# One core: a two-layer recurrent and mixture-of-experts kernel, with its norm batches reordered, sends without staging, and rows asked for ahead of two barriers

## The diff under test

In layer 0 the moments of groups 4 to 7 are taken after the scales of the second batch instead of before, the third batch's scales come ahead of the first choice of experts, and the order on TensorE and ScalarE follows. The decay matrices' exponentials, cuts and additions stand two groups earlier, and the expert tables on VectorE are made around the last group's division. In layer 1 the rows and their tags live in one array, from which the sends go directly, with slots read in place; the staging copies and their waits are gone, and GpSimd's loop is unrolled. ScalarE squares the last group's result at the head of its body instead of after the projections' copies. SyncE waits for the sends itself and asks for the first rows ahead of barriers 1 and 4; of layer 0's first weights, those of one tile are asked for ahead of the barrier instead of four. Two fills of constants are moved.

```diff
-        XN = sb("XN", [P, NT, D])
+        XN_ROWS = sb("XN_ROWS", [P, NT, ROW])
+        XN, TAG = XN_ROWS[:, :, 0:D], XN_ROWS[:, :, D:ROW]
...
-        SC = some(1, "staged0 staged1 slots_staged sent0 sent1")
+        SC = some(1, "sent0 sent1")
...
-            def stage(g, par, use, first=False):
-                if not first:
-                    hold(sp, (sc.sent0, sc.sent1)[par], n * use)
-                sp.dma_start(STAGE[par][:, :, 0:D], grp(src, g)).then_inc((sc.staged0, sc.staged1)[par], 16)
-
-            def both(g, par, use):
-                load(g + ahead, (par + ahead) % 2, use)
...
+        def sp_recurrence(sp):
+
+            def load(i, par, use):
+                hold(sp, RW.turned, i + 1)
+                sp.dma_start(R_XS[par], grp(XN, i)).then_inc((RW.xs_in0, RW.xs_in1)[par], 16)
+            for i in range(2):
+                load(i, i, 0)
+            rounds(sp, 2, G - 2, load)
...
+        def load_rows(sp, la, t, q):
+
+            at = t if la else sp.value_load(TR[0:1, bass.ds(t, 1)], min_val=0, max_val=E * REGION_TILES + E - 1)
+            sp.dma_start(F_D[q], disp[la].rearrange("(t h p) d -> p (t h) d", h=HALVES, p=P)
+                         [:, bass.ds(at * HALVES, HALVES), :]).then_inc(rows_in[q], 16)
...
-            for t in range(WB):
-                load(t, t, 0, True)
             tile_rounds(sp, WB, TILES[la], load)
...
-                if not first:
-                    hold(pool, sent[par], use * 16 * GT * c)
-                pool.tensor_copy(POS_ST[par][:, 0:c, :], POS[:, 0:c, bass.ds(g * GT, GT)]).then_inc(s.slots_staged, 1)
-                pool.tensor_copy(STAGE[par][:, :, D:ROW], grp(TAG, g)).then_inc(s.slots_staged, 1)
-                hold(pool, s.slots_staged, 2 * g + 2)
-                hold(pool, (s.staged0, s.staged1)[par], 16 * (use + 1))
-                for j in range(GT):
-                    for i in range(c):
-                        pool.indirect_dma_start(
-                            out=disp[la], out_offset=bass.IndirectOffsetOnAxis(ap=POS_ST[par][:, i, j:j + 1], axis=0),
-                            in_=STAGE[par][:, j, :], in_offset=None).then_inc(sent[par], 16)
...
                     stage(g + 1)
-                if 6 <= g < 14:
-                    cut_heads(range(2 * (g - 6), 2 * (g - 5)))
+                if 4 <= g < 12:
...
                     logits(g + LEAD)
             turn(0)
-            turn(1)
             pe.wait_ge(cols_kept, 1)
             logits(0)
+            turn(1)
+            turn(2)
+            logits(1)
             pe.wait_ge(wa_in, WA_PARAMS)
             project(0)
-            logits(1)
-            for g in range(2, LEAD):
-                turn(g)
-                logits(g)
+            logits(2)
+            turn(3)
+            logits(3)
             for g in range(G):
...
-                if 4 <= g < 12:
-                    decays(range(2 * (g - 4), 2 * (g - 3)))
+                if 2 <= g < 10:
...
             normalize(1)
+            normalize(2)
             keep_turned(1)
-            normalize(2)
+            keep_turned(2)
             keep_logits(0)
             root(2)
-            exps(0, 0)
-            keep_turned(2)
             keep_logits(1)
             normalize(3)
+            exps(0, 0)
             keep_turned(3)
             keep_logits(2)
             normalize(4)
...
             def body(g, par, use, has=(1, 1, 1, 1)):
+                if has[1]:
+                    squares(g - 1, 1 - par)
                 if has[2]:
                     keep_kvr(g + 1, 1 - par)
                 if has[1]:
-                    squares(g - 1, 1 - par)
                     roots(g - 1)
                 if has[0]:
...
-            def tiles():
-
-                n, tef = TILES[0], TEF[:, 0:TILES[0]]
+            def begins():
+
                 step(v.tensor_tensor(D_TH, D_ALL.unsqueeze(2).to_broadcast([P, E, THR]),
                                      ITHR[:].unsqueeze(1).to_broadcast([P, E, THR]), ALU.is_gt))
                 step(v.tensor_reduce(CNT[:, 1, :], D_TH, AX.X, ALU.add))
                 step(v.tensor_tensor_scan(CNT[:, 2, :], ONES[:, 0:E], CNT[:, 1, :], 0.0, ALU.mult, ALU.add))
-                v.tensor_scalar(CNT[:, 3, :], CNT[:, 1, :], -1.0, float(REGION_TILES), ALU.mult, ALU.add)
+                step(v.tensor_scalar(CNT[:, 3, :], CNT[:, 1, :], -1.0, float(REGION_TILES), ALU.mult, ALU.add))
+
+            def tiles():
+
+                n, tef = TILES[0], TEF[:, 0:TILES[0]]
...
+                if g == G - 1:
+                    begins()
                 divide(g)
+                if g == G - 1:
+                    tiles()
...
-                if g == G - 2:
-                    tiles()
-                if 10 <= g < 14:
-                    for h in range(4 * (g - 10), 4 * (g - 9)):
+                if 8 <= g < 12:
+                    for h in range(4 * (g - 8), 4 * (g - 7)):
                         v.wait_ge(toep_cut, h + 1)
                         v.scalar_tensor_tensor(out=TOEP[:, h, 0:P], in0=IDENT[:], scalar=TU[:, h:h + 1],
                                                in1=TOEP[:, h, 0:P], op0=ALU.mult, op1=ALU.add)
-            batch(0)
+            stats(0).then_inc(N0.ln_steps, 1)
             variances(0)
             v.wait_ge(consts_made, 1)
             v.tensor_scalar(IE, IE8[:], float(2 * E), None, ALU.add).then_inc(N0.tile_steps, 1)
-            batch(1)
+            stats(1)
             scales(0)
+            stats(2).then_inc(N0.ln_steps, 1)
             variances(1)
-            batch(2)
+            stats(3)
             scales(1)
+            for g in range(4, 7):
+                stats(g)
+            stats(7).then_inc(N0.ln_steps, 1)
             variances(2)
+            scales(2)
             v.wait_ge(N0.tile_steps, 1)
...
             choose(0)
             count(0)
-            scales(2)
             phi(0, 0)
...
+            chosen = [inputs(t, t, 0) for t in range(2)]
             for t in range(2):
-                out_bias(inputs(t, t, 0), t, t)
+                out_bias(chosen[t], t, t)
...
             sp.wait_ge(counts_made, 2)
-            for t in range(WB):
+            for s in (D0.sent0, D0.sent1):
+                sp.wait_ge(s, 16 * GT * G // 2)
+            load_rows(sp, 0, 0, 0)
+            first_weights(sp, 0, 0)
+            load_rows(sp, 0, 1, 1)
+            barrier(sp, 1)
+            first_weights(sp, 0, 1)
+            for t in range(2, WB):
+                load_rows(sp, 0, t, t)
                 first_weights(sp, 0, t)
...
-            sp_attention_loads(sp, 1, R_XS, (RW.xs_in0, RW.xs_in1), RW.turned, XN, 2)
+            sp_recurrence(sp)
             sp.wait_ge(RW.chunk_steps, 4 * (G - 1))
             sp.wait_ge(tiles_made, 1)
             for t in range(WB):
                 first_weights(sp, 1, t)
+            for s in (SC.sent0, SC.sent1):
+                sp.wait_ge(s, G // 2 * 16 * GT * CHOICES[1])
+            for t in range(WB):
+                load_rows(sp, 1, t, t)
             barrier(sp, 4)
...
+            made(pool.memset(TAIL, 0.0))
...
             pool.memset(ZERO4[:], 0.0).then_inc(consts_made, 1)
-            made(pool.memset(EMPTY, 0.0))
-            made(pool.memset(TAIL, 0.0))
             made(pool.iota(TAIL[:, :, :, D], [[SLOT, E], [1, 2]], base=NO_TOKEN + P * FILL, channel_multiplier=2,
                            allow_small_or_imprecise_dtypes=True))
+            pool.wait_ge(rows_zeroed, 2)
             pool.iota(EMPTY.rearrange("p (r w) -> p r w", w=ROW)[:, :, D], [[1, FILL]], base=NO_TOKEN,
...
-            pool_send(pool, 1, kv_products)
+
+            def send(g):
+                for tile in range(g * GT, (g + 1) * GT):
+                    for i in range(CHOICES[1]):
+                        pool.indirect_dma_start(
+                            out=disp[1], out_offset=bass.IndirectOffsetOnAxis(ap=POS[:, i, tile:tile + 1], axis=0),
+                            in_=XN_ROWS[:, tile, :], in_offset=None).then_inc(rows_sent[g % 2], 16)
+            rows_sent = (SC.sent0, SC.sent1)
+            kv_products(0, 0)
+            for g in range(G):
+                if g + 1 < G:
+                    kv_products(g + 1, (g + 1) % 2)
+                if g == 0:
+                    pool.wait_ge(slots_made, 1)
+                send(g)
+            for par in range(2):
+                pool.wait_ge(rows_sent[par], G // 2 * 16 * GT * CHOICES[1])
...
         def _(v):
             v.memset(ROWS, 0.0).then_inc(rows_zeroed, 1)
+            v.memset(EMPTY, 0.0).then_inc(rows_zeroed, 1)
```

More of the change, by code:

```diff
@@ L119, in program @@
         ITILE = sb("ITILE", [P, MAXT])
-        TAG = sb("TAG", [P, NT, 2])
         DST = sb("DST", [P, WB, HALVES], U32)
@@ L338, in program @@
         STAGE = [sb(f"STAGE{i}", [P, GT, ROW]) for i in range(2)]
-        POS_ST = [sb(f"POS_ST{i}", [P, 2, GT], U32) for i in range(2)]
         def load_b2(sp, la):
@@ L386, in first_weights, with load @@
             load_result(sp, la, e, t)
```

(29 more changed lines are left out.)

## The program it belongs to

```python
# x: 32 sequences of 256 tokens, 128 features, float32; 8,192 tokens in all
# Layer 0
n = layernorm(x)
Q, K, V = n @ Wq, n @ Wk, n @ Wv                              # 16 heads of 8, no softmax
Qf, Kf = elu(Q) + 1, elu(K) + 1
s = (Qf @ (Kf^T V)) / (Qf @ sum(Kf) + 1e-6) @ Wo              # per sequence and head
e = argmax(n @ centroids.T)                                   # one of 8 experts per token
y = n + relu((layernorm(n) * ln_g[e] + ln_b[e]) @ W1[e] + b1[e]) @ W2[e] + b2[e]
x = x + s * silu(y)
# Layer 1
n = layernorm(x)
d = shift(n) - n                                              # shift by one token
r, k, v = (n + d * maa_i) @ w_i.T                             # i = r, k, v; 16 heads of 8
g = silu((n + d * maa_g) @ w_g.T)
y[t] = sum over j < t of (r[t] . k[j]) * w**(t - j - 1) * v[j] + u * (r[t] . k[t]) * v[t]
s = (groupnorm(y) * ln_g + ln_b) * g @ w_o.T
a, b = the two best of n @ gate_w + gate_b; p = softmax of the two
f = p_a * ffn_a(n) + p_b * ffn_b(n)                           # ffn: gelu(n @ w1 + b1) @ w2 + b2
x = x + s * silu(f)
```

## Baseline

| | |
|---|---|
| median of 3 runs | 1087.01 us (1086.47 to 1088.29) |
| the profiled execution's own time | 1081.98 us |
| its span | 1080.2 us |
| busy: TensorE, VectorE, GpSimd, ScalarE | 867.6, 712.7, 575.6, 458.2 us |
| recurrence, 510 to 725 us (215.0 us): TensorE, VectorE, GpSimd busy | 202.67, 201.88, 176.07 us |
| start, 0 to 37.2 us: TensorE, VectorE, ScalarE, GpSimd busy | 14.70, 18.90, 16.82, 9.28 us |
| DMA: moved, mean | 142.86 MB, 132 GB/s |

### Its profile

The page is one execution under the profiler, slowest core; times in us unless marked ns, Lnnn a source line. Parts: engine busy times, 40 slices in busy tenths (PEclk is TensorE's granted clock), DMA queues, the critical chain, the costliest instruction groups (busy, mean ns, idle before and its releaser), DMA issues.

```text
span 1080.2 us, 21146 instructions
## 1 busy us (share of the span) xinstructions
PE 867.6 (80%) x5592; PEld 788.8 (73%) x5592; DVE 712.7 (66%) x1863; ACT 458.2 (42%) x960; POOL 575.6 (53%) x582
## 2 busy tenths in 40 slices
PE   3788985999994059579999999994999999999800
PEld 2677874989994049368888888883999999999800
DVE  5588695444441598899999999994344444444358
ACT  4467631444442374214343444442444444444355
POOL 3257574345553751256787888874355555555500
PEclk9899997999998555689999999997999999999955
DMA  7901014667771310111121111133566777776478
GB/s 200 404 31 36 26 46 147 168 201 215 210 209 56 107 39 1 59 40 40 60 69 54 64 59 64 44 96 101 166 208 209 211 216 210 210 210 200 133 214 258
DMA packets 174839, 142.86 MB, mean 132 GB/s; under 512 B 14638, under 2 KB 150540, under 8 KB 173516
## 3 DMA queue, kind: packets, MB, share of 16 engines
q1 hardware_dynamic: 161612, 115.13, 36.2%
q0 software_dynamic: 13184, 27.22, 7.3%
HBM read 90.80 MB, written 43.11 MB: 124 GB/s over the span
## 4 chain that ended last, share of the span: by engine, by line
PE 44%; POOL 17%; DVE 16%; issue 12%; DMA 4%; ACT 3%; POOLq 2%; DVEq 1%; SPq 0%; ACTq 0%
PE PS L750 17%; PE PS L740 17%; POOL disp L430 9%; POOL XN L1910 5%; PE PS L731 2%; PE PS L647 2%; DMA ybuf<-ARENA,DST 2%; POOLq L250 1%; POOL disp L518 1%; PE PS L583 1%; DVE ARENA L1669 1%; DMA ARENA<-ybuf 1%; DVE ARENA L1158 1%; DVE ARENA L1289 1%; DVE ARENA L1302 1%
## 5 line engine op out<-in xcount | busy, mean ns | idle before, releaser
L450 POOL DMA_INDIRECT ybuf<-ARENA,DST x220 | 212.9, 968 | 233.5 <-DVE ARENA L1595 197.7
L1019 ACT ACTIVATE ARENA<-PS,ARENA 128x256 f32<-128x256 f32 x440 | 172.3, 474 | 250.3 <-PE PS L740 213.2
L750 PEld LDWEIGHTS PS<-XN,ARENA 128*128 128x128 f32 x1760 | 213.5, 192 | 5.8
L750 PE MATMUL PS<-XN,ARENA 128*128 128x128 f32 x1760 | 214.2, 275 | 0.0
L740 PE MATMUL PS<-ARENA,XN 128*128 128x256 f32 x880 | 210.9, 383 | 2.6 <-DVE ARENA L1576 1.2
L740 PEld LDWEIGHTS PS<-ARENA,XN 128*128 128x128 f32 x880 | 160.2, 192 | 21.7 <-issue 2.5
L811 PE MATMUL PS<-XN,TOEP 128*128 128x256 f32 x512 | 154.7, 384 | 6.5 <-DVE ARENA L1685 6.5
L430 POOL DMA_INDIRECT disp<-STAGE,POS_ST x128 | 128.9, 1007 | 51.1 <-issue 36.0
L1910 POOL TENSOR_TENSOR XN<-ARENA 128x1024 f32<-128x1024 f32 x48 | 93.7, 1984 | 52.7 <-ACT ARENA L1066 52.2
L812 PEld LDWEIGHTS PS<-XN,TOEP 128*128 128x128 f32 x512 | 98.1, 192 | 13.6
L518 POOL DMA_INDIRECT disp<-STAGE,POS x64 | 64.1, 1002 | 73.9 <-DVE POS L1251 57.3
(11 more groups left out here) (237 smaller groups left out, 1465.5 us busy)
## 6 DMA issues: line engine op xcount, KB each, us to landing
XN<-in_L_ffn_w SPq DMA_DIRECT2D x142, 256.0 KB
XN<-in_L_ffn_W SPq DMA_DIRECT2D x78, 256.0 KB
ARENA<-disp SPq DMA_DIRECT2D x110, 130.0 KB, 2.6
disp<-XN SPq DMA_DIRECT2D x10, 1040.0 KB, 15.4
ARENA<-ybuf SPq DMA_DIRECT2D x32, 256.0 KB, 4.4
X<-in_L_attn_x SPq DMA_DIRECT2D x16, 256.0 KB, 4.0
ARENA<-ybuf SPq DMA_DIRECT2D x8, 512.0 KB, 4.1
ARENA<-XN SPq DMA_DIRECT2D x16, 256.0 KB, 2.3
```

Of the source, the lines that this page charges most:

```text
L450: pool.indirect_dma_start(out=ybuf, out_offset=bass.IndirectOffsetOnAxis(ap=DST[:, q, h:h + 1], axis=0), in_=F_Y[q % 2][:, h, :], in_offse ...
L750: last = pe.matmul(PS[:, 6 + par, h * D:(h + 1) * D], F_H[par][:, c, h * P:(h + 1) * P], F_W2[q][:, c, :], start=(c == 0), stop=(c == FC - 1))
L1019: last = nc.scalar.activation(F_H[par][:, c, :], PS[:, 2 + 2 * par + c // 2, (c % 2) * SLOT:(c % 2 + 1) * SLOT], func, bias=F_PAR[par][:, ...
```

## Expected

The prediction took the time as five stages between barriers, each judged by what ends it. Savings of 8 + 1 + 3.5 + 3.5 + 13 = 29 us took 1087 to 1058 us, range 1046 to 1071.

## Timing with the edit

New time over old: 0.9741, so faster.

The changed kernel took 1059.12 us (median of 4 runs, 1058.19 to 1059.88) against 1087.10 us (1086.47 to 1088.29) in the same comparison, a ratio of 0.9741 (0.9724 to 0.9758). The forecast was 1058 us. The two profiled executions are closer, with spans of 1080.2 and 1058.1 us: before's profiled execution took 1081.98 us while its others, in all comparisons, took 1081.1 to 1088.7 us, the later ones at mean granted clocks of 0.897 down to 0.886, so the traces account for 22.1 of the 28.0 us, and the rest lies in executions of which there is no trace.

A forecast was written before the change was run, and what follows sets the result against it.

The forecast's parts named there:

- The start: Layer 0's attention loop: moments of groups 4 to 7 leave VectorE's first stretch, loop starts 8 us earlier and passes it on.
- the 19 of the forecast: At the start, group 3's scales reach ScalarE near 19 us instead of 31.
- One microsecond from moving decay cuts out of GpSimd's tail: End of the attention loop: two pairs of decay cuts leave GpSimd's tail, saving 1 us.
- Rows ahead of barrier 1: First barrier: rows asked for ahead are there when it opens, saving 4.5 us; later weights 1 to 3 take back 1.
- the late weights: After barrier 1: weights 1 to 3 come later, which takes back 1 us.
- Rows ahead of barrier 4: Fourth barrier: the rows' 4.36 us, behind a bias load, go the same way, saving 3.5 us.
- The recurrence: Layer 1's recurrence: 11 us from the loop and 2 us in the tail's two sends, 13 us.
- the 11 us forecast for the loop: Recurrence loop: 16.4 us a group instead of 17.2, so 0.8 for each of 14 groups.
- GpSimd's staging and VectorE's wait for squares: Recurrence, per group: GpSimd waits 0.95 us for staging, copies 0.3; VectorE waits 0.95 for squares, which the reorder removes.
- the next limit: Recurrence without staging: VectorE limits next, busy 201.88 of 215 us or 16.2 a group; 16.4 expected.

## Looking back

### Why the prediction was right in its total, and where its terms missed

The forecast was 1058 us, the kernel took 1059.12 against 1087.10. The main cause is three savings, each shown by putting its part back while the changed kernel took 1059.28 us: the old order at the start gave 1069.92 us (10.6 more), the first rows asked for after the two barriers, with all first weights ahead of barrier 1, gave 1069.10 us (9.8 more), and the old recurrence, with staging and late squares, gave 1068.23 us (9.0 more). The three sum to 29.4 us against a measured 28.0, but the first two went past the state before: the loop's second projection began at 39.09 us instead of before's 37.17, and the last send ahead of barrier 1 took 5.06 us to land instead of 3.67. In the traces of before and changed the start gave 9.0 us, the recurrence with barrier 4 gave 11.7, and layer 0's experts behind barrier 1 gave 1.4.

- **The start, forecast 8 us: borne out.** The argument was that VectorE's moments of later groups and a late scaling held groups 1 to 3, and that the attention loop would pass an earlier start on. ScalarE normalized group 3 from 19.07 us on instead of 30.85, near the 19 of the forecast. The second projection began 9.0 us earlier (28.20 instead of 37.17), and GpSimd reached the first barrier 8.5 us earlier (169.85 instead of 178.32). With the old order put back that barrier came at 179.54 us.
- **One microsecond from moving decay cuts out of GpSimd's tail: not seen.** From the second projection to the drain (GpSimd's last stretch ahead of the barrier) it took 141.15 us before and 141.65 after. One microsecond can't be told there: five traces with the changed kernel's code up to that barrier took 138.91 to 142.44 us, the two shortest at a granted TensorE clock of 0.95, the others at 0.93 and 0.94.
- **Rows ahead of barrier 1, forecast 4.5 less 1: mis-sized.** Drain to drain the stage fell by 1.4 us. The entry did gain: from the end of the drain to the first expert matmuls it took 2.6 us (175.15 to 177.74) instead of 5.2 (183.62 to 188.81). But TensorE then ran at a granted clock of 0.50, the lower of its two levels (1.2 GHz), for the first eight matmuls and 0.67 in the next stretch, where before it had 0.63 and then 1.00; those eight took 3.75 us instead of 2.95, and the next eight 2.57 instead of 1.73, 1.6 us together. The windows of the changed kernel and then of the one before (stretch, its length, busy us of TensorE and the weight loads, VectorE, ScalarE, GpSimd, then granted clock, DMA share, GB/s):

```profile
177.70:181.50 3.80, 3.76 (x10) 2.92 (x11) 1.30 (x7) 0.00 (x0) 0.00 (x0) 0.50 0.88 254
181.50:184.50 3.00, 3.00 (x12) 2.54 (x12) 0.72 (x5) 1.57 (x4) 0.00 (x0) 0.67 0.86 237
```
```profile
188.80:191.75 2.95, 2.95 (x11) 2.38 (x11) 1.17 (x6) 0.00 (x0) 0.00 (x0) 0.63 0.36 90
191.75:193.60 1.85, 1.85 (x12) 1.58 (x10) 0.00 (x0) 1.57 (x4) 0.00 (x0) 1.00 0.35 55
```

  The Trainium skill, "TensorE: Matmul & The Clock Gate", "What's actually happening", says that "the default state is throttled, and activity releases the throttle". The trace agrees: 0.50 behind the wait, 1.00 once matmuls had run. What TensorE did ahead of the entry differs too: before, it worked on the last group during the drain and then stood idle for 6.54 us, in the changed kernel for 12.03 us, as the last column of its first transposes behind the barrier shows (before, then changed):

```profile
187.27 0.69 PE L731 MATMUL PS<-IDENT,ARENA 128*128 128x128 f32 x2 [6.54 <-DMA ARENA<-disp]
```
```profile
175.74 1.09 PE L678 MATMUL PS<-IDENT,ARENA 128*128 128x128 f32 x4 [12.03 <-DVEq L1485]
```

  So the earlier rows do not bear all of that loss: with the rows asked for after the barrier the first eight matmuls ran at 0.50 as well, and the sixteen took 5.35 us, against 6.32 in the changed kernel and 4.68 before. The sum had counted only the late weights as a loss, and that loss isn't seen: from the end of the sixteen to the next drain it took 147.77 us (184.48 to 332.25) instead of 148.39 (193.70 to 342.09). Fewer weights ahead of the barrier rather helped: the last send landed in 2.29 us instead of 3.67.
- **Rows ahead of barrier 4, forecast 3.5 us: a little low.** With the rows asked for after the barrier, recurrence and barrier took 4.7 us longer (298.07 instead of 293.39).
- **The recurrence, forecast 13 us: mis-sized, it gave 7 to 9.** In the two traces recurrence and barrier 4 fell by 11.7 us, of which 4.7 are the rows; with staging and late squares both put back the whole took 9.0 us more. Of the 11 us forecast for the loop, 5.7 came: from the second pass of the mixes to the last it took 253.86 us (439.43 to 693.29) instead of 259.51 (450.29 to 709.80). The argument that GpSimd's staging and VectorE's wait for squares stood side by side held: with either put back a group took 17.47 or 17.29 us, with both 17.28, so neither part alone would have quickened the loop. The step that failed is the next limit, 16.4 us a group from VectorE's busy time of 16.2. The group takes 16.84. VectorE was busy 206.43 of 215 us in the changed kernel, 16.2 a group, as forecast, but so was TensorE, at 206.98, which the forecast left out though it was as busy as VectorE in the kernel before (202.67 and 201.88 us). The two wait for each other in turn, here in the 11 groups of 508 to 693 us:

```profile
L737 PE MATMUL PS<-WT,ARENA 128*128 128x128 f32 x264 | 32.3, 279 | 6.3 <-DVE ARENA L1622 6.3
```
```profile
L1638 DVE TENSOR_TENSOR ARENA<-PS,ARENA 128x1024 f32<-128x1024 f32 x22 | 26.8, 1220 | 5.4 <-PE PS L759 5.4
```

  TensorE's projections wait for VectorE's mixes and VectorE's products for TensorE's decay products, some 0.5 us a group each. The chain of waits runs as a ring through VectorE, TensorE and ScalarE and closes only every 16.8 us; busy time says nothing of it.
- **Why the total came out close.** That was luck in part. The terms sum to 29 us, and the two traces differ by 22.1 us. The rest of the measured 28.0 us is that before's profiled execution, 1081.98 us, was 5.1 us under the median of its runs, while that of the changed kernel was 0.8 over. The mean granted clock points the same way: of seven later executions of the kernel before on one chip, that at 0.897 took 1081.08 us, that at 0.892 1084.28 and the five at 0.886 to 0.889 1085.85 to 1087.38, while the changed kernel ran at 0.895 to 0.899. On a second chip it was less regular (1082.58 at 0.897, 1088.71 at 0.891, 1087.19 at 0.886), and why the clocks differ stays open. So terms that were too large met a difference that the traces do not hold; the closeness of the total is no proof of each term.

### What to carry to other kernels

When one engine sets a loop's pace, look for the wait of the next engine before the first is freed: here either of two changes alone left the loop at 17.3 to 17.5 us a group, and only both brought 16.84. The new pace is then read from the ring of waits through all engines rather than from the next engine's busy time: two engines busy 16.2 us a group that wait for each other gave 16.84. A load asked for ahead of a barrier saves its time there, but part of it goes back if TensorE comes out of the wait at its lower clock: at barrier 1, against the rows asked for after it, the entry was 2.2 us shorter and the next sixteen matmuls 1.0 us longer.

### What the runs showed of the hardware

- GpSimd's stretch ahead of a barrier had a length of its own: 5.30 us at barrier 1, 6.44 at barrier 2 and 2.50 at barrier 5, in each of the eight traces, whatever was changed ahead of it.
- Two memsets of constants on GpSimd held VectorE up at the start. In the timeline before (begin, length, engine, line, operation), two of VectorE's operations on four columns, both TENSOR_SCALAR, ended with GpSimd's memsets, at 6.79 and 6.77 us and at 8.68 and 8.65 us; a TENSOR_TENSOR beside the second memset took 0.16 us:

```profile
4.94 1.83 POOL L1883 MEMSET XN<- 128x2080 f32 x1
...
6.21 0.58 DVE L1174 TENSOR_SCALAR ARENA<-ARENA 128x4 f32<-128x4 f32 x1
...
6.82 1.83 POOL L1884 MEMSET XN<- 128x2080 f32 x1
6.83 0.16 DVE L1176 TENSOR_TENSOR ARENA<-ARENA 128x4 f32<-128x4 f32 x1
7.02 1.66 DVE L1179 TENSOR_SCALAR ARENA<-ARENA 128x4 f32<-128x4 f32 x1
```
```profile
6.62 0.26 DVE L1127 TENSOR_SCALAR ARENA<-ARENA 128x4 f32<-128x4 f32 x1
```

  The second fence is the changed kernel's timeline, with the memsets moved: the operation that had taken 1.66 us took 0.26. The Trainium skill, "SBUF — State Buffer", "Who interferes with whom", says of a VectorE instruction in its two-port mode and GpSimd that "whoever issues first gets the shared pair for the whole instruction" and that the other one blocks, and it counts tensor_scalar among those that can enter that mode; the 1.66 us against 0.26 agree, though no trace shows the mode.
- GpSimd and VectorE were also slower side by side, in the recurrence with staging put back alone: where VectorE's subtraction of 128x512 ran beside the end of GpSimd's products and its copy of 128x8 slots, the copy took 0.66 us instead of 0.18 and the subtraction up to 1.60 instead of 0.68.
